# Sparse scores of an attention stage, multiplied from two halves of TensorE's rows

## What was changed

The weights and biases of the sparse queries and keys are stacked twice instead of being padded with zeros, so that `Qs` and `Ks` hold the same 64 features in partitions 0 to 63 and in 64 to 127. A sparse job multiplies keys 0 to 511 from the first 64 partitions and keys 512 to 1023 from the other 64, each with 64 rows. The output banks, the semaphores, the order and all evictions are as they were.

```diff
                         await_emptied(pe, "sparse_project", b, 0)
                         await_emptied(pe, "sparse_project", b, 1)
-                        whole(job, Qs[:, i * P:(i + 1) * P], lambda cols: Ks[:, cols])
+                        for c in range(2):
+                            rows, cols = slice(c * R3, (c + 1) * R3), slice(c * HALF, (c + 1) * HALF)
+                            mm = pe.matmul(slot(*job)[:, cols], Qs[rows, i * P:(i + 1) * P], Ks[rows, cols], start=True, stop=True)
+                        mm.then_inc(fills(*job), 1)
...
-    rows = lambda w: np.concatenate([w, np.zeros((128 - w.shape[0], 128), w.dtype)])
-    o["d_w_qk"] = np.stack([L["in_proj_w"][0:128].T, L["in_proj_w"][128:256].T, rows(L["Qp_w"]).T, rows(L["Kp_w"]).T], 1)
+    twice = lambda w: np.concatenate([w, w])
+    o["d_w_qk"] = np.stack([L["in_proj_w"][0:128].T, L["in_proj_w"][128:256].T, twice(L["Qp_w"]).T, twice(L["Kp_w"]).T], 1)
...
-    o["d_par"] = np.concatenate([col(L["in_proj_b"][0:256]), col(L["Qp_b"]), col(L["Kp_b"]), col(L["out_proj_b"]),
+    o["d_par"] = np.concatenate([col(L["in_proj_b"][0:256]), col(twice(L["Qp_b"])), col(twice(L["Kp_b"])), col(L["out_proj_b"]),
```

## What the kernel has to compute

```python
Q = src @ Qp_w.T + Qp_b                      # R = 64 features
K = src @ Kp_w.T + Kp_b
V = src @ Vp_w.T + Vp_b
QK = jnp.einsum('bqr,bkr->bqk', Q, K) / math.sqrt(R)
aw = jax.nn.softmax(QK, axis=-1)
topv, topi = jax.lax.top_k(aw, max(1, int(s * 0.2)))
sparse_attn = jnp.zeros_like(aw).at[bi, si, topi].set(topv)
sparse_attn = sparse_attn / (jnp.sum(sparse_attn, axis=-1, keepdims=True) + 1e-09)
sparse_output = jnp.einsum('bqk,bkd->bqd', sparse_attn, V)
fused = sig * dense_output + (1.0 - sig) * sparse_output
```

## Where the time went without the edit

| what | value |
|---|---|
| median of 3 runs | 2975.46 us |
| the profiled execution: time, span | 2972.58 us, 2970.8 us |
| busy: PE, DVE, ACT, POOL | 2498.8, 2245.7, 1831.1, 790.4 us |
| mean granted TensorE clock | 0.932 of full speed |
| 1550 to 1650 us (first sparse and `max` jobs) | PE 74.69 us busy, DVE 81.23, ACT 35.43; clock 0.69 |
| 1815 to 1870 us (sparse jobs of the second sequence) | PE 50.23 of 55 us busy, DVE 41.65, ACT 34.54; clock 1.00 |
| 2087 to 2142 us (sparse jobs of the third) | PE 50.03 of 55 us busy, DVE 44.53, ACT 33.71; clock 1.00 |

### One profiled run, no edit

One profiled execution on the slowest core, in us unless ns is written; L12 is line 12 of the kernel. 1 busy time (PEld: TensorE's weight loads), 2 busy tenths in 40 slices (PEclk: granted clock), 3 DMA queues, 4 the chain that ended last, 5 costly groups with the idle time before them and its releaser, 6 DMA issues. The chain is left out here.

```text
span 2970.8 us, 36719 instructions
## 1 busy us (share of the span) xinstructions
PE 2498.8 (84%) x12104; PEld 1115.6 (38%) x12104; DVE 2245.7 (76%) x3054; ACT 1831.1 (62%) x3278; POOL 790.4 (27%) x525
## 2 busy tenths in 40 slices
PE   7666966668999889999967899999899999897885
PEld 2222322225777437776321223322432343233332
DVE  6999699977887448886348998799789979960335
ACT  5334543337888459886442876787688668864453
POOL 3668256765444025442030010001000000000121
PEclk7779977888999989999986999999999999998998
DMA  2223032320000000000010010001000100001000
GB/s 82 99 85 113 9 115 71 106 80 1 2 1 2 31 7 2 1 2 1 0 33 36 26 39 17 28 14 39 18 33 9 39 17 34 8 2 50 0 14 14
DMA packets 28835, 95.18 MB, mean 32 GB/s; under 512 B 5588, under 2 KB 6720, under 8 KB 26048
## 3 DMA queue, kind: packets, MB, share of 16 engines
q1 hardware_dynamic: 28080, 90.81, 8.9%
q10 hardware_dynamic: 576, 2.10, 0.2%
HBM read 81.49 MB, written 11.40 MB: 31 GB/s over the span
## 5 line engine op out<-in xcount | busy, mean ns | idle before, releaser
L1666 ACT ACTIVATE d_PT<-d_ps 128x512 f32<-128x512 f32 x1024 | 569.7, 595 | 188.2 <-PE d_ps L1604 182.6
L1879 DVE TENSOR_REDUCE d_mx<-d_ps 128x1 f32<-128x1024 f32 x512 | 609.0, 1218 | 55.6 <-PE d_ps L1554 51.2
L1604 PE MATMUL d_ps<-d_QS,d_KS 128*128 128x512 bf16 x1024 | 371.5, 387 | 58.7 <-ACT d_PT L1666 42.7
L222 PE MATMUL m_ps<-m_hC,m_ident 128*128 128x512 f32 x512 | 302.0, 724 | 108.8 <-POOL m_hC L216 99.9
L414 ACT ACTIVATE m_ps<-m_dt,m_neg_a 128x512 f32<-128x512 f32 x256 | 176.5, 691 | 324.0 <-DVE m_hs L568 211.4
L1554 PE MATMUL d_ps<-d_KS,d_QS 96*128 96x512 bf16 x1024 | 327.6, 403 | 44.2 <-DVE d_mx L1879 17.8
L1615 PE MATMUL d_ps<-d_PT,d_Vd 128*9 128x512 f32 x2048 | 271.4, 602 | 0.7 <-ACT d_PT L1666 0.7
L216 POOL TENSOR_TENSOR m_hC<-m_hs,m_Cs 128x1024 f32<-128x1024 f32 x86 | 211.1, 2459 | 192.8 <-DVE m_hs L568 183.9
L1604 PEld LDWEIGHTS d_ps<-d_QS,d_KS 128*128 128x128 bf16 x1024 | 93.8, 97 | 390.8 <-ACT d_PT L1666 330.1
L824 POOL TENSOR_TENSOR l_t<-l_t 128x512 f32<-128x512 f32 x128 | 162.8, 1272 | 214.6 <-DVE l_t L1167 214.6
L222 PEld LDWEIGHTS m_ps<-m_hC,m_ident 128*128 128x128 f32 x512 | 106.3, 223 | 275.9 <-POOL m_hC L216 175.7
(11 more groups left out here) (318 smaller groups left out, 4825.6 us busy)
## 6 DMA issues: line engine op xcount, KB each, us to landing
m_Cs<-m_scratch_c SPq DMA_DIRECT2D x64, 512.0 KB, 3.8
m_xpad<-m_scratch_b SPq DMA_DIRECT2D x32, 512.0 KB, 4.8
d_KS<-d_scratch_qk SPq DMA_DIRECT2D x16, 576.0 KB
d_QS<-d_scratch_qk SPq DMA_DIRECT2D x48, 192.0 KB
d_scratch_qk<-d_shared SPq DMA_DIRECT2D x24, 256.0 KB, 3.4
xT<-in_xT SPq DMA_DIRECT2D x4, 512.0 KB, 3.7
l_tab<-in_l_tables SPq DMA_DIRECT2D x2, 1024.0 KB, 4.9
summed<-d_shared ACTq DMA_DIRECT2D x4, 512.0 KB, 2.6
```

The lines of the kernel that those rows point to most:

```text
L222: mm = pe.matmul(out[:, c * HALF:(c + 1) * HALF], lhsT, rhs(c), start=start, stop=stop)
L1604: pe.matmul(ps[:, e % 2], KS[:, h, kb * P:(kb + 1) * P], QS[:, h, c * HALF:(c + 1) * HALF], start=True, stop=True).then_inc(st_mm, 1)
L1666: act.activation(PT[:, n % 2, e // 2, e % 2 * HALF:(e % 2 + 1) * HALF], ps[:, e % 2], ACT.Exp).then_inc(exp_a, 1)
L1879: dve.tensor_reduce(mx[:, k:k + 1], slot(*job), AX_X, ALU.max).then_inc(empties(*job), 1)
```

## On the chip

Run time stayed within half a per cent, down by 0.41%.

The changed kernel takes 2965.14 us, the median of 7 runs (2956.7 to 2968.45); the kernel before took 2975.87 us in its 7 runs. The ratio is 0.9959, with a 95% interval of 0.9944 to 0.9974: 10.7 us less. The time lies inside the range, 5 us above the predicted 2960 us; of the 16 us that were expected two thirds came.

What follows compares the result with a forecast made beforehand. The prediction took TensorE to set the pace in the steady dense-attention stage. Of 20 us from 24 jobs it kept 15 us, plus 1 us from the first sequence: 16 us less, 2960 us, range 2949 to 2971.

Steps and rivals of the forecast that it cites:

- The halves overlap: Sparse-attention score jobs: products on different rows run side by side, as eight weighing records take 1.04 us instead of 3.4.
- A job falls from 1.88 to 1.03 us: Each of the 32 sparse score jobs on TensorE was to get 0.85 us shorter, to about 1.03 us.
- TensorE sets the pace of the stage: Steady part of the dense-attention stage: TensorE sets the pace, busy 50.2 of 55 us from 1815 to 1870 us.
- Three quarters of 20 us arrive: Last three sequences: 24 jobs x 0.85 is 20 us, 15 us kept because some jobs then wait for VectorE or a bank.
- One microsecond from the first sequence: First sequence: ScalarE runs four steps per block without idling, so only the first job counts, about 1 us.
- The way to the slower side: Halves run serially, each job pays about 0.4 us for its shape on 24 jobs, 2985 us; chance of slower 0.06.

## Looking back

### Why the direction held and the size fell short

The stretch below is that of the last three sequences, from ScalarE's eviction of the second sequence's sparse keys to its last eviction of the stage's turned output: 908.7 us before and 897.8 us after.

The main cause of the measured 10.7 us: the two halves of the keys run side by side on TensorE, so a sparse job's scores are ready after 1.13 us instead of 1.88, and ScalarE, which goes through its work in a fixed order, waits 37.6 us instead of 48.3 for the maxima of these scores. An added 0.61 us of VectorE ahead of each maximum, with TensorE's program untouched, put that wait back to 48.3 us and the kernel to 2975.89 us, the time that it has without the change (2974.42 us in the same rounds, ratio 1.0008 with an interval of 0.9996 to 1.002). Where ScalarE doesn't wait for the maximum, at the fifth job of a sequence, the same 0.61 us of VectorE moved its next eviction by 0.00 us.

- **The halves overlap: right.** The prediction inferred it from the weighing products, whose eight records on four groups of output columns took 1.04 us. With both halves taken from the same rows a job took 1.98 us, with different rows 1.13 us: 0.85 us, the amount that was expected of the overlap.
- **A job falls from 1.88 to 1.03 us: a little too much.** It fell to 1.13 us, by 0.75 and not 0.85. The narrow shape costs 0.10 us in the job's own length and 0.30 us of TensorE over entry and exit together. The Trainium skill's page "TensorEngine Tiling (Array Packing)", section Key Properties, says that a change of tiling mode drains the engine; the trace agrees, with these 0.30 us per job. The sum of the prediction put this term at nothing without a reason, and said that no run priced it. The kernel before did: the weighing, on four groups of columns, started 0.31 us behind the matmul ahead of it (1828.11 to 1828.42 us), where a full-shape job started after 0.22 us (1825.74 to 1825.96).
- **TensorE sets the pace of the stage: wrong as it was put.** It was read from a busy share of 50.2 of 55 us. Scores in bf16, which free 1.28 us of TensorE per job in the full shape, shortened the stretch by 12.2 us, where 24 x 1.28 is 31 us; at the job looked at, TensorE then sat idle for 0.67 us until VectorE freed a slot. Where VectorE still has another maximum of 1.23 us to do, a job gains only until that one ends. A third product in each job, 0.855 us, did lengthen the stretch by 17.5 of 20.5 us, but through ScalarE's wait, which grew by 18.1 us. The Trainium skill's page "TensorEngine Tiling (Array Packing)", section PSUM Bottleneck, says that tiling speeds up TensorE but not the eviction of PSUM; the trace agrees, with VectorE's maximum of a job at 1.23 us and ScalarE's eviction at 1.11 us before and after.
- **Three quarters of 20 us arrive: the term that was mis-sized.** 24 jobs times 0.85 us, less a quarter for new waits, gave 15 us. 10.9 us came in the stretch of these jobs, 0.45 per job instead of 0.64. That TensorE's passage through the job looked at also became 0.45 us shorter is chance: the single jobs gave from 0 to 0.84 us. The quarter itself was not worked out from rows, so that the forecast came within 5 us owes something to luck. The kind of limit that was named, waits for VectorE, is the right one, but its size is read job by job and not taken as a quarter. Of the eight jobs of a sequence, two follow closely on another one, and ScalarE waited 0 and 0.19 us for their maxima even before; nothing was to be gained there. The first gave 0.12 us, because VectorE was busy with other work when its scores came. The other five gave 0.54 to 0.84 us each, some because VectorE had waited only 0.51 or 0.71 us for the scores: once the job is hidden behind the maximum ahead of it, a shorter one is worth no more.
- **One microsecond from the first sequence: wrong, it gave none.** The stretch with its eight jobs took 265.3 us before and 265.2 after. ScalarE's work on a block, three activations with the reading of their sums (the prediction counted four steps) in 3.46 us, set the pace there, as the prediction said, and its first eviction, which should have started sooner, now waited 2.29 us for GpSimd instead of 2.64 us for the maximum.
- **The way to the slower side (halves one after the other, 0.4 us of shape per job, 2985 us): not what happened, and priced too high.** With the halves forced one after the other the kernel took 2977.95 us. The shape took 0.30 us of TensorE per job, 7.2 us on 24 jobs, and the stretch grew by 2.1 us: only 0.19 us of the 0.30 lie ahead of the end of the scores (0.09 on entry, 0.10 in the job), and five of the eight jobs of a sequence made ScalarE wait so much longer.

What stays open: how much of the 1.3 to 2.5 us, by which some of the kernels run here took longer between the sparse jobs of one sequence and those of the next, is due to a lower granted clock. The two went together each time, but no run changed the clock alone.

### What to carry to other kernels

Where products have 64 rows, putting two of them on different rows nearly halved their time here (1.13 us for 1.98), less a price for the change of shape (0.30 us of TensorE). What that brings is not read from TensorE's busy share but from the consumer that goes through its work in order: list its waits for this job one by one, and count from each no more than the wait itself. Here nearly the whole gain could be read as the fall of one wait, ScalarE's for the maxima, and in five changed kernels the time from one sparse job to the next moved with it.

### What the runs showed of the hardware

Changing the shape has a price on both sides: the first record of a 64-row job started 0.31 us behind the matmul ahead of it, against 0.22 us in the full shape, and the matmul behind four serial records started 1.92 us after their beginning, against 1.71 us. The job of four serial records took 1.98 us in place of 1.88; a full-shape job took 1.98 us too where TensorE had been idle for 1.47 us ahead of it.

The shorter jobs of the first sequence, which TensorE waits between, ran at a lower granted clock. The stretch from 1550 to 1575 us, before and then after (busy PE, PEld, DVE, ACT, POOL with counts, then the granted clock, the DMA share and GB/s):

```profile
1550.00:1575.00 25.00, 13.26 (x29) 4.49 (x30) 9.94 (x15) 24.53 (x44) 0.00 (x0) 0.99 0.27 100
```

```profile
1550.00:1575.00 25.00, 12.77 (x26) 2.97 (x26) 9.96 (x16) 23.86 (x43) 0.60 (x1) 0.55 0.34 115
```

The granted clock fell from 0.99 to 0.55 of full speed, nearly the lower of its two levels (1.2 of 2.4 GHz); from 1555 to 1560 us it was 0.50. Jobs of the changed kernel in this stretch, with TensorE's idle time ahead of them in brackets:

```profile
1551.96 1.36 PE L1584 MATMUL d_ps<-d_Ks,d_Qs 64*128 64x512 f32 x4 [2.36 <-ACT d_qf L1706]
...
1555.41 2.08 PE L1584 MATMUL d_ps<-d_Ks,d_Qs 64*128 64x512 f32 x4 [2.09 <-ACT d_qf L1706]
```

In the kernel before, TensorE had been idle for 1.03 to 1.47 us ahead of each of these jobs and worked 1.98 us on it. After, it was idle for over 2 us, the clock fell, and a job took up to 2.08 us: the saving was gone. The longer idle time is not shown to be the reason. With both halves taken from the same rows, TensorE was idle for 2.91 us ahead of its first job, as in the kernel before (2.92 us), and then worked without a break, its records 0.85 us apart where they are 0.43 us apart at full clock, and the clock was 0.51:

```profile
1550.00:1575.00 25.00, 25.00 (x31) 8.64 (x29) 10.45 (x15) 22.75 (x41) 1.37 (x1) 0.51 0.33 115
```

In the same stretch it was 0.50 with scores in bf16 in the full shape and 0.93 with a third product. Why it fell stays open. It cost the eight blocks nothing, since ScalarE, with 3.46 us per block, sets the pace there: its eighth eviction started 28.53 us behind that of the keys, against 28.88 us before.
